# First layer: one packed word of sample numbers a tile, wi ahead of the last tile's wo, and half 0's routing moved behind the up-projections

## The diff under test

Ten things are altered, all in the first layer and the routing of half 0:

- SP reads the first tile's four numbers singly, each followed by its wi load. VectorE packs the four numbers of every tile into one word (from the constants `digit`), and SP reads one word a tile and takes the numbers out by shifts and masks. wi of tile t+1 is issued before wo of tile t, and waits for `h_done` of the tile that had the slot.
- The residual x is added in the down-projection's bank by a matmul of `x_t` with the identity; x by rows is no longer loaded. gamma and beta of all tiles are made once at the start into `gb` (SBUF); the down bank holds only 128 columns.
- All `keep_busy` matmuls are gone. TensorE makes the up-projection of tile t+1 ahead of the transposes and the down-projection of tile t.
- VectorE's residual, scale and shift take two instructions ahead of the variance's result and one behind it (they took two and three).
- The logits of half 0 come after the down-projection of tile 6, ranks, base and block experts after that of tile 7. VectorE's routing work is placed anew between tiles 4 to 7.
- POOL's indirect writes of half 0 go out two by two between tile 6's and 7's `pow`, four after tile 7's.
- The zeroing of the grouped buffer in DRAM is issued after tile 6's copy instead of at the start, with one contiguous piece a partition.
- SP issues the weights of eight expert blocks ahead of the load of the grouped rows (it was two).
- The table of biases is loaded before `x_t` and copied first; the Silu for the time embedding goes behind half 0's routing.
- The softplus of the style vector goes from behind tile 0's copy to behind tile 1's.

```diff
@@ -348,20 +350,37 @@
         def _(sp):
             sp.dma_start(ids[:, :], ids_d).then_inc(d_ids, 16)
             sp.dma_start(early[:, :], early_d).then_inc(d_early, 16)
+            sp.dma_start(table_raw[:, :], tables_d).then_inc(d_table, 16)
             sp.dma_start(x_t[:, :], x_t_d).then_inc(d_xt, 16)
-            sp.dma_start(table_raw[:, :], tables_d).then_inc(d_table, 16)
             sp.wait_ge(d_ids, 16)
+            def l0_wi(b, e):
+                sp.dma_start(l0_w[:, b % WSLOTS, 0:F], wi_d[:, bass.ds(e, F)]).then_inc(d_wi[b // J % TSLOTS], 16)
+
+            def l0_wo(b, e):
+                sp.dma_start(l0_w[:, b % WSLOTS, F:2 * F], wo_d[:, bass.ds(e, F)]).then_inc(d_wo[b // J % TSLOTS], 16)
+
+            def of_word(t):
+
+                word = sp.value_load(words[0:1, t:t + 1], min_val=0, max_val=F * (E ** J - 1))
+                return [(word >> (DIGIT * j)) & (F * (E - 1)) for j in range(J)]
+
+            experts = []
+            for j in range(J):
+                experts.append(sp.value_load(ids[0:1, j:j + 1], min_val=0, max_val=E - 1) * F)
+                l0_wi(j, experts[j])
+            sp.wait_ge(words_ready, 1)
             for t in range(T):
-                if t * J >= WSLOTS:
-                    sp.wait_ge(o_done, t - WSLOTS // J + 1)
-                tile = range(t * J, (t + 1) * J)
-                experts = [sp.value_load(ids[0:1, b:b + 1], min_val=0, max_val=E - 1) for b in tile]
-                for b, e in zip(tile, experts):
-                    sp.dma_start(l0_w[:, b % WSLOTS, 0:F], wi_d[:, bass.ds(e * F, F)]).then_inc(d_wi[t % TSLOTS], 16)
-                for b, e in zip(tile, experts):
-                    sp.dma_start(l0_w[:, b % WSLOTS, F:2 * F], wo_d[:, bass.ds(e * F, F)]).then_inc(d_wo[t % TSLOTS], 16)
-                if t == 0:
-                    sp.dma_start(rows_tm[:, :, :], x_tm_d).then_inc(d_xtm, 16)
+                last = experts
+                if t + 1 < T:
+                    experts = of_word(t + 1)
+                    if t + 1 >= TSLOTS:
+                        sp.wait_ge(h_done, t + 2 - TSLOTS)
+                    for j in range(J):
+                        l0_wi((t + 1) * J + j, experts[j])
+                if t >= TSLOTS:
+                    sp.wait_ge(o_done, t + 1 - TSLOTS)
+                for j in range(J):
+                    l0_wo(t * J + j, last[j])
...
@@ -400,9 +419,8 @@
                     sp.dma_start(yk[:, :, i, :], rows[:, :, i, :]).then_inc(d_yk[4 * hv + i], 16)
 
             for g in range(NBLK):
-                if g == 2:
+                if g == MSLOTS:
                     gathered(0)
-                if g == MSLOTS:
                     sp.wait_ge(o_done, T)
                     sp.dma_start(bias[:, :, :, :, :], fside_d).then_inc(d_bias, 16)
                 if g == SLOT_BLOCKS + 4:
...
+            def row_norm(t):
+
+                pool.wait_ge(var_ready, t + 1)
+                power(rstd[:, t % 2, 0:1], stat[:, t % 2, 0, 7:8], 1e-12, rstd_ready, veps[:, 2 * t:2 * t + 1])
+
+            def turned_norm(t):
+
+                pool.wait_ge(var2_ready, t + 1)
+                power(rstd[:, t % 2, 1:2], stat[:, t % 2, 1, 7:8], 1e-5, rstd2_ready, veps[:, 2 * t + 1:2 * t + 2])
...
-            for t in range(T):
-                row_norm(t, 0)
-                row_norm(t, 1)
-                if t == 4:
-                    token_norm(0)
-                if t == T - 2:
-                    for i in range(4):
-                        spread(0, i)
+            for t in range(5):
+                row_norm(t)
+                turned_norm(t)
+            token_norm(0)
+            row_norm(5)
+            turned_norm(5)
+            row_norm(6)
+            spread(0, 0)
+            spread(0, 1)
+            turned_norm(6)
+            row_norm(7)
+            spread(0, 2)
+            spread(0, 3)
+            turned_norm(7)
...
+            act.wait_ge(d_table, 16)
+            act.activation(table[:, :], table_raw[:, :], ACT.Copy).then_inc(table_hi_ready, 1)
             b7 = bank[7]
             act.wait_ge(hyp_done, 1)
             act.activation(hyp[0:64, 0, :], b7[0:64, 0:32], ACT.Copy).then_inc(hyp_ready, 1)
+            act.wait_ge(front_done, 1)
+            act.activation(b1_rows[:, :], bank[H_BANK[0]][0:E, :], ACT.Copy).then_inc(front_kept, 1)
...
+            def gamma_beta(i):
+                act.wait_ge(front_done, i + 2)
+                act.activation(gb[:, 2 * i:2 * i + 2, :, :].rearrange("p t g d -> p (t g d)"), bank[2 + i][:, :], ACT.Copy)\
+                    .then_inc(front_kept, 1)
...
+            def fresh_rows():
+                act.wait_ge(xg_zeroed, 1)
+                act.dma_start(xg_d.rearrange("(p b) d -> p b d", p=P), xg[:, :, :]).then_inc(d_zero, 16)
...
+            gelu(0)
+            gamma_beta(0)
+            gamma_beta(1)
+            style_hidden()
+            gelu(1)
+            gamma_beta(2)
+            gamma_beta(3)
+            h_copy(0)
+            gelu(2)
+            h_copy(1)
+            softplus()
+            for t in range(2, 5):
+                gelu(t + 1)
+                h_copy(t)
+            layer_scale(0)
+            gelu(6)
+            squares(0)
+            h_copy(5)
+            gelu(7)
+            h_copy(6)
+            fresh_rows()
+            rows_out(0)
+            h_copy(7)
             router_exp(0)
+            time_embedding()
...
+            dve.tensor_scalar(subj[:, :], ids_f[0:B, B:2 * B], small("sample_row", B), None,
+                              ALU.is_equal).then_inc(subj_ready, 1)
+            link(dve.tensor_tensor(digits[:, :], ids_f[:, 0:B], small("digit"), ALU.mult))
+            link(dve.tensor_reduce(words_f[:, :], digits[:, :].rearrange("p (t j) -> p t j", j=J), AX.X, ALU.add))
+            dve.tensor_copy(words[:, :], words_f[:, :]).then_inc(words_ready, 1)
...
             def residual(t):
 
-                o = bank[O_BANK[t % 2]]
+                o, own = bank[O_BANK[t % 2]], stat[:, t % 2, 0, :]
                 dve.wait_ge(o_done, t + 1)
-                link(dve.tensor_tensor(row[:, :], o[:, 0:D], rows_tm[:, t, :], ALU.add))
-                row_stats(row[:, :], 0)
+                link(dve.bn_stats(own[:, 0:6], o[:, 0:D]))
+                then(dve.bn_aggr(own[:, 6:8], own[:, 0:6]), var_ready, t + 1)
+
+            def residual_scale(t):
+
+                dve.wait_ge(front_kept, t // 2 + 2)
+                dve.scalar_tensor_tensor(row[:, t % 2, :], bank[O_BANK[t % 2]][:, 0:D], stat[:, t % 2, 0, 6:7], gb[:, t, 0, :],
+                                         ALU.subtract, ALU.mult).then_inc(o_read, 1)
 
             def residual_norm(t):
-                o = bank[O_BANK[t % 2]]
-                link(normalised(row[:, :], row[:, :], 0, 2 * t + 1))
-                link(dve.tensor_tensor(row[:, :], row[:, :], o[:, 2 * D:3 * D], ALU.mult))
-                then(dve.tensor_tensor(row[:, :], row[:, :], o[:, 3 * D:4 * D], ALU.add), o_read, t + 1)
+
+                own = row[:, t % 2, :]
+                dve.wait_ge(o_read, t + 1)
+                dve.wait_ge(rstd_ready, t + 1)
+                link(dve.scalar_tensor_tensor(own, own, rstd[:, t % 2, 0:1], gb[:, t, 1, :], ALU.mult, ALU.add))
...
-            for t in range(T):
+            link(dve.tensor_copy(rot_c[:, :, :], bank[6][:, 0:8 * T].rearrange("p (t c) -> p t c", c=8)))
+            def scale_rows():
+
+                dve.wait_ge(softplus_ln, 1)
+                link(dve.scalar_tensor_tensor(affine[:, 0, :], hyp[:, 4, :], 0.0, hyp[:, 5, :], ALU.max, ALU.add))
+                link(dve.tensor_scalar(affine[:, 0, :], affine[:, 0, :], 1e-8, None, ALU.add))
+
+            def time_rows():
+
+                dve.wait_ge(ada_done, 1)
+                dve.tensor_scalar(affine[:, 2, :], bank[3][:, 0:32], col("b_ada"), 1.0, ALU.add, ALU.add)
+                dve.tensor_scalar(affine[:, 3, :], bank[3][:, 32:64], col("b_ada", 1), col("bo"), ALU.add, ALU.add)
+
+            for t in range(4):
                 residual(t)
-                if t == 4:
-                    center(0)
-                if t == 5:
-                    choose_first(0)
-                if t == 6:
-                    places(0)
+                residual_scale(t)
                 residual_norm(t)
                 rotate(t)
-                if t == 4:
-                    token_variance(0)
-                if t == 5:
-                    choose_second(0)
-                if t == 6:
-                    experts(0)
                 rotate_norm(t)
-                if t == 4:
-                    affine_rows(0)
-                if t == 5:
-                    count_blocks(0)
+            residual(4)
+            residual_scale(4)
+            center(0)
+            residual_norm(4)
+            rotate(4)
+            scale_rows()
+            token_variance(0)
+            residual(5)
+            residual_scale(5)
+            rotate_norm(4)
+            affine_rows(0)
+            residual_norm(5)
```

(149 more changed lines are left out.)

76 lines of the change are left out of this document (13 added, 63 removed).

## The program it belongs to

```python
# first layer: B = 32 samples, S = 32 rows, D = 128, F = 512
h = gelu(x @ Wi[expert_idx] + bi[expert_idx])         # 128 -> 512
o = h @ Wo[expert_idx] + bo[expert_idx]               # 512 -> 128
r = o + x
y = (r - mean(r)) * rsqrt(var(r) + 1e-12) * gamma[expert_idx] + beta[expert_idx]
y = rotate(y, theta, phi)                             # pairs of each four features turned
# second layer (experts), in two halves of 512 rows
h = layernorm(y) * ln_g + ln_b
h = (h - mean_over_rows_of_sample(h)) * rsqrt(var_over_rows_of_sample(h) + 1e-8)
h = h * (softplus(gamma_s) + 1e-8) + beta_s           # gamma_s, beta_s: small MLP of subject_ids
gates, idx = top_k(softmax(h @ router_w), 2)
x = y + sum_k gates[k] * expert[idx[k]](h)
# third layer: adaptive layernorm of x, attention of 16 heads, feed-forward
```

## The kernel as it stood

| what | value |
|---|---|
| time, median of 3 runs | 251.38 us (250.13 to 253.34) |
| time of the profiled execution | 249.19 us |
| its span | 247.4 us |
| busy: TensorE / VectorE / ScalarE / GpSimd | 190.6 / 115.6 / 108.5 / 117.2 us |
| chain that ended last, by engine | PE 46%, DVE 16%, ACT 12%, POOL 11%, issue 8%, DMA 6% |
| q1 queue: bytes, share of 16 engines | 41.30 MB, 49.3% |
| SP's wait for `expert_of`, once | 20.9 us |
| SP's waits for the grouped rows in DRAM | 12.8 us |

### Profiler output for the unedited kernel

The page is one execution under the profiler, slowest core; times in us unless marked ns, Lnnn a source line. Parts: engine busy times, 40 slices in busy tenths (PEclk is TensorE's granted clock), DMA queues, the critical chain, the costliest instruction groups (busy, mean ns, idle before and its releaser), DMA issues.

```text
span 247.4 us, 5098 instructions
## 1 busy us (share of the span) xinstructions
PE 190.6 (77%) x1706; PEld 158.6 (64%) x1706; DVE 115.6 (47%) x377; ACT 108.5 (44%) x297; POOL 117.2 (47%) x151
## 2 busy tenths in 40 slices
PE   1699979993999401899999899399773379469995
PEld 1477656662676201799989799399662159445784
DVE  1550555574735351342530065871039787863250
ACT  2355511130030320547456576249964064945452
POOL 4000132226104566048877799899956534721120
PEclk9999999998597955599999999889998557955999
DMA  6999999999400705999888995970012000000011
GB/s 186 207 348 405 402 382 350 319 305 321 166 3 0 212 25 139 377 363 391 296 256 233 312 353 170 317 260 32 32 36 85 0 3 1 0 3 3 0 44 45
DMA packets 28860, 45.64 MB, mean 184 GB/s; under 512 B 3226, under 2 KB 11418, under 8 KB 28578
## 3 DMA queue, kind: packets, MB, share of 16 engines
q1 hardware_dynamic: 25426, 41.30, 49.3%
q0 software_dynamic: 1472, 3.03, 3.4%
q10 hardware_dynamic: 1936, 0.99, 2.4%
HBM read 40.76 MB, written 4.54 MB: 183 GB/s over the span
## 4 chain that ended last, share of the span: by engine, by line
PE 46%; DVE 16%; ACT 12%; POOL 11%; issue 8%; DMA 6%; SPq 0%; DVEq 0%; POOLq 0%; ACTq 0%
PE bank L1259 41%; POOL y_rows L472 3%; POOL xg_rows L460 3%; ACT hid L660 3%; ACT vb L697 2%; DVE rows_tm L1099 2%; ACT kx L686 2%; POOL rstd L439 2%; DMA early<-in_early 2%; DMA xg<-xg_rows 1%; DMA y_rows<-eo,back_u 1%; POOL sums L439 1%; PE bank L1328 1%; DVE sc L1127 1%; DVE x_t L1120 1%
## 5 line engine op out<-in xcount | busy, mean ns | idle before, releaser
L660 ACT ACTIVATE hid<-bank,b_col 128x128 f32<-128x128 f32 x120 | 34.2, 369 | 26.6 <-PE bank L1259 26.4
L472 POOL DMA_INDIRECT y_rows<-eo,back_u x30 | 29.7, 991 | 19.1 <-ACT eo L669 12.4
L1259 PE MATMUL bank<-l_w,hid 128*128 128x128 f32 x240 | 33.4, 283 | 6.8 <-DVE eo L1093 4.0
L1259 PE MATMUL bank<-xg_t,l_w 128*128 128x128 f32 x240 | 34.2, 290 | 1.4 <-ACT xg_t L649 1.4
L1259 PEld LDWEIGHTS bank<-l_w,hid 128*128 128x128 f32 x240 | 29.9, 196 | 8.1 <-issue 4.2
L1259 PEld LDWEIGHTS bank<-xg_t,l_w 128*128 128x128 f32 x240 | 31.2, 204 | 2.3 <-ACT xg_t L649 2.0
L438 POOL TENSOR_SCALAR veps<-stat 128x1 f32<-128x1 f32 x16 | 3.5, 222 | 59.4 <-DVE stat L877 59.3
L1259 PE MATMUL bank<-early 128*128 128x128 f32 x154 | 25.5, 310 | 5.4 <-DMA early<-in_early 5.4
L1259 PEld LDWEIGHTS bank<-early 128*128 128x128 f32 x154 | 22.2, 219 | 11.6 <-issue 6.1
L613 ACT ACTIVATE gel<-bank 128x512 f32<-128x512 f32 x8 | 4.8, 595 | 37.4 <-PE bank L1259 37.3
L460 POOL DMA_INDIRECT xg_rows<-hfx,place_u x16 | 16.1, 1008 | 4.7 <-issue 4.7
(11 more groups left out here) (216 smaller groups left out, 395.4 us busy)
## 6 DMA issues: line engine op xcount, KB each, us to landing
l_w<-in_w SPq DMA_DIRECT2D x60, 256.0 KB, 4.3
l_w<-in_wi SPq DMA_DIRECT2D x32, 256.0 KB, 5.4
l_w<-in_wo SPq DMA_DIRECT2D x32, 256.0 KB, 5.9
bias<-in_fside SPq DMA_DIRECT2D x1, 2048.0 KB, 11.1
xg<-xg_rows SPq DMA_DIRECT2D x2, 709.5 KB, 6.4
late<-in_late SPq DMA_DIRECT2D x1, 1026.0 KB, 8.3
yk<-y_rows SPq DMA_DIRECT2D x8, 128.0 KB, 2.3
xg_rows<-xg ACTq DMA_DIRECT2D x1, 967.5 KB, 16.5
```

Source lines behind the costliest of these rows:

```text
L472: pool.indirect_dma_start(y_d[hv][:, :], bass.IndirectOffsetOnAxis(ap=back_u[:, hv, k:k + 1], axis=0), eo[:, g % EO, :], None).then_inc(d_ ...
L660: act.activation(hid[:, g % HID, w], bank[HID_BANK[g % 2]][:, w], ACT.Relu, bias=b1_col[:, hv, c, k:k + 1]).then_inc(relu_ready, 1)
L1259: return pe.matmul(out, lhsT, rhs, start=start, stop=stop)
```

## On the chip

Faster: a run takes 4.8% less time than it did.

| | before | with the change |
|---|---|---|
| time, median | 250.75 us (249.67 to 253.34, 4 runs) | 241.46 us (238.86 to 244.18, 4 runs) |
| ratio | | 0.952, 95% interval 0.939 to 0.965 |
| time of the profiled execution | 249.19 us | 238.86 us |
| its span | 247.4 us | 237.1 us |
| busy: TensorE / VectorE / ScalarE / GpSimd | 190.6 / 115.6 / 108.5 / 117.2 us | 176.4 / 111.0 / 112.9 / 117.6 us |

The ratio compares undisturbed executions alone, so it is a little lower than that of the two medians. The change made the kernel 4.8% faster, about 12 us; the profiled spans differ by 10.3 us.

What follows compares the result with a forecast made beforehand. The first turn of gathered rows, set by the first layer and half 0's routing, was taken to bound the end; 6 us up to tile 3's norm plus 9 us of routing gave 15 us, 251.4 to 236.5 us, range 229 to 244.

Steps and rivals of the forecast that it cites:

- Both gains in the sum: First layer and routing of half 0: 6 us up to tile 3's norm plus 9 us to the turn, 15 us together.
- Tiles 0 to 3: First layer: about 4.8 us a tile on VectorE instead of 5.76; tile 3's norm at 44 to 45 us, 6 us earlier.
- tile 0's down-projection about where it was: TensorE's front part: tile 0's down-projection keeps about its old time, as the front has more matmuls now.
- Supply: SP's tile loads: number reads take about a third of 2.85 us, so DMA engines bound loads, some 5.2 us a tile.
- The routing stretch: From tile 3's norm: last indirect write about 33 us after it, turn about 39 us after it, 9 us less.
- The landing of the writes: Before the turn: the rows' load, behind eight weight pairs (12 us of issue), ends its wait about when the writes land.
- the stated way to the other side: TensorE without fillers at half clock from first layer into expert blocks: eats the 15 us, ends at 257 us; slower 0.02.

## Looking back

### Why the prediction was right, and where its terms missed

**The cause of the gain.** The first turn of gathered rows, ahead of which no expert block can start, begins at 88.59 us instead of 98.13 us, and what follows it lasts about the same (148.5 and 149.3 us). That is 9.54 of the 10.3 us between the profiled spans (247.4 and 237.1 us). It is 9.48 us won between tile 3's norm and the issue of the last indirect write, 3.05 us won up to tile 3's norm, and 2.99 us lost between that issue and the turn. The last write follows tile 7's second `pow` by 4.95 us in every kernel traced, so what moved it is that tile 7 is done 12.5 us sooner. The prediction named this turn as what sets the end, and it holds in all eight kernels traced: their turns lie between 86.5 and 98.1 us, the rest always takes 148.1 to 150.0 us.

The predicted 236.5 us (229 to 244) stands against 241.46 us measured (before: 250.75 us; ratio 0.952). The forecast was 15 us; 10.3 us by the spans came. Both gains in the sum came out smaller than forecast, 3 us instead of 6 and 6.5 us instead of 9; the stated range was wide enough to hold both misses.

**Tiles 0 to 3, the first mis-sized term.** Tile 3's norm was forecast at 44 to 45 us, 6 us earlier; it came at 47.03 us, 3.05 us earlier. The step that failed is "tile 0's down-projection about where it was": it ends at 27.49 us, and ended at 24.66 us. The table is ready 5.3 us earlier (11.0 instead of 16.3 us), and the first up-projection's bias matmul starts at 11.29 instead of 17.04 us. But TensorE then has the gamma and beta matmuls, two groups of rotation matmuls and the second up-projection ahead of tile 0's down-projection, and does all of them at the long durations: eight 128x512 matmuls in 1.93 us, the down-projection in 1.94 us where it had taken 1.08 us. The durations fell at about 23 us before and at 29.7 us with the change.

With ten of the old identity matmuls (fillers) put back into tile 0 they fell at 22.0 us, and tile 3's norm was at 46.76 us in spite of 4.0 us more work for TensorE. So the missing fillers do delay the short durations in these traces, but putting them back won only 0.27 us; most of the 2.83 us is the front's own work. Another 0.7 us went to tile 2, which took 5.44 us instead of 4.7 us, as TensorE waited 1.1 us for its copy behind the softplus and its table loads on ScalarE.

**Supply.** Tile loads were forecast at 5.2 us a tile; SP issues wi every 5.3 us in the mean (13.23 to 39.78 us), against 6.6 us before. VectorE was forecast at 4.8 us a tile, and tile 1 did take 4.8 us from first to last instruction, 5.76 us before. With SP's old part put back (four number reads a tile, wi and wo of the same tile one after the other) tile 3's norm came at 51.99 us instead of 47.03 us, and the ratio was 0.972. TensorE's two waits for wi ahead of that norm are only 1.9 us of this; the other 3 us came with its long durations, which lasted until 42.7 us. In the kernel before, TensorE waited for no wi at all: what SP's new part is worth depends on the rest of the change. The packed word and the new order of the loads were not tried apart.

**The routing stretch: the sum near, the stated reason not.** From tile 3's norm to the end of GpSimd's last write instruction the prediction read 43.7 us and forecast about 33 us by summing VectorE's new order; it took 34.2 us (to the issue, 42.75 and 33.27 us). Its reason was that the places no longer wait for tile 7's up-projection. They had not waited for it: before, the places are cast at 74.67 us and tile 7's up-projection starts at 75.94 us, and with the change they stand behind both projections of tile 7. What waited before was GpSimd, whose first write stood behind tile 6's second `pow` (4.25 us after the places were cast, with the change 1.03 us), and tile 7, whose second `pow` precedes the last write by 4.95 us in all eight kernels. That `pow` came 37.80 us after tile 3's norm before and 28.32 us after it with the change; that tile 7 goes through faster, the other half of the prediction's reason, is right.

With TensorE and ScalarE put back into the old order (logits ahead of tile 6's up-projection) the last write was issued 37.85 us after tile 3's norm instead of 33.27 us, the turn came 5.8 us later and the kernel was at 0.976 of before. With GpSimd's old order (four writes only after both `pow` pairs of tile 6) it was 36.60 us, the turn was 2.8 us later, and the ratio 0.960. With the routing as changed this stretch took 33.27 us also in the kernel with the rows loaded early and in one with identity matmuls in the front's gaps, but 34.98 us with identity matmuls in tile 0 and 34.34 us with SP's old part, so single traces scatter here by up to 1.7 us. In the last two tile 7's down-projection took 1.94 us instead of 1.60 us and the matmuls of the ranks behind it ran long too (1.43 us instead of 0.81 us). VectorE's new placing and the removed fillers of tiles 4 to 7 were not put back alone; what they are worth in this stretch is not shown.

**The landing of the writes, the second mis-sized term.** From the end of that last write instruction to the turn the prediction allowed 6 us (39 less 33), where it had been 4.3 us; it took 7.3 us. It said that SP's eight weight pairs end at about the time the writes land, and gave them no effect on the landing. SP's issues do end at 82.6 us. But the last write, issued at 80.30 us, landed 5.35 us later, where it had taken 2.28 us, beside 4 MB of weights issued from 70.7 us on. With the load of the rows ahead of block 2's weights, so that only two blocks' weights are issued ahead of them and have landed by then, the last write landed after 2.30 us, the turn came at 86.54 us, and the kernel was at 0.938 of before, 236.85 us. The Trainium skill, "DMA: Bandwidth & Descriptors", section "Queues, rings and completion order", says that each DMA engine goes round the queues that have work, a packet at a time; the longer landing beside the loads, 5.35 against 2.30 us, agrees. The prefetch gave nothing back: with and without it the rest lasted 148.5 and 148.1 us. The blocks are bound by TensorE, as was forecast: it is busy for 49.0 of the 52 us from 95 us on.

**The clock, the stated way to the other side.** It was said that TensorE could fall to half its clock without fillers and keep it into the expert blocks. In the front the durations were indeed long for 6 to 7 us more, but from there to 58 us they are short and the granted clock is 1.00. From 58 to 70 us it is 0.72 to 0.76, much as before (0.73 from 61.5 to 72 us). Between 70 and 88 us it is 0.50, with 2.1 us of work in 18 us, and the first blocks start at or near that level in both kernels (0.54 and 0.50). With TensorE's old order and no fillers it does happen earlier: a granted clock of 0.50 from 51 to 62 us.

### What to carry to other kernels

Find the one event that the rest of the kernel hangs on and sum each engine's order up to it; that sum held within 1.3 us for the stretch summed in this way, while "the same as before" for a part whose instructions had changed did not. A sum can come out near with a wrong reason: check in the rows of before what a result really waited for. A prefetch that is off the critical path in bytes can lie on it in latency: do not start bulk loads while small transfers that the next stage waits for are still to land, unless the prefetched data is itself waited for. A supply that is not waited for in the old kernel says nothing of the new one: once the consumer is made faster, ask again which wait ends last.

### What the runs showed of the hardware

- An indirect write of 128 rows landed 2.28 and 2.30 us after its issue in the two kernels where only two blocks' weights were issued ahead of the rows, and 3.69 to 5.39 us after it in the six where it was eight (5.35 us with the change, at 277 GB/s from 70 to 88 us).
- In the first 23 to 42 us the profile gives a granted clock of 1.00, but matmuls take the time that they take elsewhere at a granted clock of 0.50: eight of 128x512 took 1.93 us at 12 us, and 1.93 us at 60.6 us in the kernel with TensorE's old order, in a window with 0.50. So in these traces the durations, not the clock column, tell the level at the start, which is 1.2 GHz. The Trainium skill, "TensorE: Matmul & The Clock Gate", section "What's actually happening", says that the gate knows two levels, half and full; the windows that hold one level alone read 0.50 and 1.00 here, which agrees, while the durations differ by 1.8 (1.93 and 1.06 us).
- When they fell differed between kernels with the same front: between 29 and 30 us with the change and with TensorE's old order, at about 34 us with the rows loaded early and with GpSimd's old order. This moved tile 3's norm by 0.9 to 1.2 us and has to be taken off before two such kernels are compared. With SP's old part, where TensorE waited twice for wi, it was 42.7 us. What decides was not tried.
- Eight fillers in and around the idle gaps between 8 and 12 us did nothing to the durations. With four between 17.4 and 19.5 us (and six after it) the short ones began at 22.0 us, outside the 29 to 34 us of the kernels without them; this is one trace. Why the early ones did not count stays open.
